# Local layers of a two-block transformer: the order of row transfers, value transfers and norm statistics within a round

## The diff under test

In SyncE's loop the three row transfers of tile r-5 are issued ahead of the two value transfers of tile r-1. In VectorE's loop the two copies of transposed probabilities come ahead of the norm's statistics, and both rotations come ahead of the norm itself.

```diff
@@ vector_b
+                if 0 <= r - 4 < N:
+                    turned(r - 4, 0)
+                    turned(r - 4, 1)
                 n = r - 5
                 if 0 <= n < N:
                     dv.wait_ge(ld_h[n % RH], h_in[n])
...
                     spread(hS[n % RH][:, :], stat[n % 4], f_eps)
-                if 0 <= r - 4 < N:
-                    turned(r - 4, 0)
-                    turned(r - 4, 1)
                 if 0 <= r - 1 < N:
                     rotate(r - 1, 0)
+                if 0 <= r - 1 < N:
+                    rotate(r - 1, 1)
                 n = r - 5
                 if 0 <= n < N:
                     dv.wait_ge(f_rstd, n + 1)
                     normal(nn[n % 2][:, :], hS[n % RH][:, :], stat[n % 4]).then_inc(f_n, 1)
-                if 0 <= r - 1 < N:
-                    rotate(r - 1, 1)
@@ sync_b
             for r in range(N + 5):
-                n = r - 1
-                if 0 <= n < N:
-                    j = TILES[n][2]
-                    i, i1 = n % RV, (n + 1) % RV
-                    sp.wait_ge(b_vc, n + 1)
-                    sp.wait_ge(b_o, max(n - RV + 2, 0))
-                    sync.dma_start(va[i][P - BLK:, :, :], vv[i][0:BLK, :, :]).then_inc(ld_va[i], 16)
-                    if j < TPB - 1:
-                        sync.dma_start(va[i1][0:WIN, :, :], vv[i][P - WIN:, :, :]).then_inc(ld_va[i1], 16)
                 n = r - 5
                 if 0 <= n < N:
                     b, l, j, t = tile(n)
...
                     if n < N - 1:
                         sync.dma_start(hS[i1][0:1, half:], x[P - 1:P, t, half:] if j < TPB - 1 else zrow[:, :]).then_inc(
                             ld_edge[n % RH], 16)
+                n = r - 1
+                if 0 <= n < N:
+                    j = TILES[n][2]
+                    i, i1 = n % RV, (n + 1) % RV
+                    sp.wait_ge(b_vc, n + 1)
+                    sp.wait_ge(b_o, max(n - RV + 2, 0))
+                    sync.dma_start(va[i][P - BLK:, :, :], vv[i][0:BLK, :, :]).then_inc(ld_va[i], 16)
+                    if j < TPB - 1:
+                        sync.dma_start(va[i1][0:WIN, :, :], vv[i][P - WIN:, :, :]).then_inc(ld_va[i1], 16)
```

## What the kernel has to compute

```python
def shift_token(t):                       # second half of the features comes from the row before
    t1, t2 = jnp.split(t, 2, axis=-1)
    t2 = jnp.pad(t2, ((0, 0), (1, 0), (0, 0)))[:, :-1]
    return jnp.concatenate([t1, t2], axis=-1)

def _layer(x, wqkv, qs, ksc, wo, lg, lb, w1, b1, w2, b2):
    h = shift_token(x)
    q, k, v = jnp.split(h @ wqkv, 3, axis=-1)          # to 8 heads of 64
    q, k = l2norm(q) * qs, l2norm(k) * ksc
    q, k = rotary_xpos(q, k)
    o = local_attention(q, k, v)                       # blocks of 64 queries, the block itself and the one before
    x = x + o @ wo
    h = shift_token(x)
    mu, var = h.mean(-1, keepdims=True), h.var(-1, keepdims=True)
    h = (h - mu) / jnp.sqrt(var + 1e-05) * lg + lb
    a, g = jnp.split(h @ w1 + b1, 2, axis=-1)
    return x + (a * jax.nn.gelu(g, approximate=False)) @ w2 + b2
```

## The kernel as it stood

| what | value |
|---|---|
| time, median of 3 runs | 1415.49 us (1414.63 to 1417.16) |
| the profiled execution's own time | 1418.1 us |
| its span in the profile | 1416.3 us |
| mean granted TensorE clock over the span | 0.965 of full speed |
| busy, share of the span: PE, DVE, ACT, POOL | 85%, 58%, 58%, 29% |
| local layers, 563 to 929 us: 26 rounds' row transfers | one round in about 14.6 us |
| window 701 to 759 us, 58 us: PE, DVE, ACT, POOL busy | 47.47, 39.81, 42.93, 38.51 us |
| granted clock in that window | 0.97 |

### One profiled run, no edit

How to read it: one execution, slowest core, us unless ns; L and a number is a source line. 1 busy time by engine, 2 the same in 40 slices (tenths; PEclk the granted TensorE clock), 3 DMA queues, 4 the chain that set the end, 5 groups by cost and what they waited for, 6 DMA issues and landing times.

```text
span 1416.3 us, 22767 instructions
## 1 busy us (share of the span) xinstructions
PE 1207.2 (85%) x8496; PEld 825.3 (58%) x8528; DVE 827.9 (58%) x1870; ACT 822.3 (58%) x1841; POOL 411.3 (29%) x391
## 2 busy tenths in 40 slices
PE   6999999999999868787877878876677778889997
PEld 3455554555555336665666656664455457777996
DVE  4867677787677176766767666674555534323313
ACT  2577777766766656776777777772332255433332
POOL 2310010120100077665666656662212100000001
PEclk8999999999999989999999999999899989999999
DMA  5300000000000011010010100102200000000000
GB/s 149 94 16 1 16 0 16 16 1 16 16 1 1 8 31 29 17 28 21 17 29 21 25 21 21 28 11 63 72 23 0 1 1 1 1 1 1 16 0 16
DMA packets 33501, 29.82 MB, mean 21 GB/s; under 512 B 15172, under 2 KB 26224, under 8 KB 33008
## 3 DMA queue, kind: packets, MB, share of 16 engines
q1 hardware_dynamic: 32960, 27.78, 7.7%
q10 hardware_dynamic: 432, 0.59, 0.1%
HBM read 13.15 MB, written 1.05 MB: 10 GB/s over the span
## 4 chain that ended last, share of the span: by engine, by line
PE 54%; DVE 16%; ACT 15%; DMA 8%; SPq 3%; issue 3%; POOL 1%; POOLq 0%; ACTq 0%; DVEq 0%
PE psum L252 9%; PE psum L227 9%; PE psum L1162 8%; DMA f_h<-x 7%; PE psum L236 7%; DVE a_mx L394 3%; ACT b_p L773 3%; DVE b_pT L876 2%; PE psum L1150 2%; PE psum L276 2%; ACT L761 2%; PE psum L686 2%; PE psum L1152 2%; PE psum L1151 2%; ACT c_p L1280 2%
## 5 line engine op out<-in xcount | busy, mean ns | idle before, releaser
L394 DVE TENSOR_REDUCE a_mx<-psum 128x1 f32<-128x1024 f32 x256 | 304.7, 1221 | 112.2 <-PE psum L252 112.1
L342 ACT ACTIVATE a_p<-psum 128x512 f32<-128x512 f32 x512 | 269.7, 603 | 117.6 <-PE psum L236 116.9
L252 PE MATMUL psum<-a_alone,a_q 128*128 128x512 f32 x512 | 221.0, 439 | 12.4 <-DVE a_mx L394 7.4
L236 PE MATMUL psum<-a_shifted,a_alone 128*128 128x512 f32 x512 | 200.4, 397 | 1.8 <-ACT a_p L342 1.8
L252 PEld LDWEIGHTS psum<-a_alone,a_q 128*128 128x128 f32 x512 | 96.1, 190 | 140.8 <-DVE a_mx L394 81.4
L773 ACT ACTIVATE b_p<-psum,b_mx,b_ss 128x128 f32<-128x128 f32 x256 | 113.9, 458 | 39.9 <-DVE b_mx L902 39.9
L227 PE MATMUL psum<-a_p,a_v 128*9 128x512 f32 x1024 | 133.8, 595 | 2.7 <-ACT a_oT L371 2.7
L1267 ACT ACTIVATE d_h<-psum 128x512 f32<-128x512 f32 x128 | 74.0, 598 | 105.3 <-PE psum L1152 101.1
L1162 PE MATMUL psum<-d_pj,d_h 128*128 128x128 f32 x1024 | 120.7, 276 | 8.3 <-ACT d_h L1267 8.3
L1162 PEld LDWEIGHTS psum<-d_pj,d_h 128*128 128x128 f32 x1024 | 117.9, 192 | 12.1 <-ACT d_h L1267 10.8
L236 PEld LDWEIGHTS psum<-a_shifted,a_alone 128*128 128x128 f32 x512 | 95.6, 188 | 31.0 <-ACT a_p L342 16.3
(11 more groups left out here) (195 smaller groups left out, 2365.5 us busy)
## 6 DMA issues: line engine op xcount, KB each, us to landing
b_va<-b_v SPq DMA_DIRECT2D x60, 128.0 KB, 2.3
a_alone<-a_k SPq DMA_DIRECT2D x32, 128.0 KB, 2.4
b_rot<-in_c_rot SPq DMA_DIRECT2D x2, 1024.0 KB, 6.6
d_fc_in<-in_fc_w SPq DMA_DIRECT2D x8, 256.0 KB, 2.7
d_pj<-in_proj_w SPq DMA_DIRECT2D x8, 256.0 KB, 5.2
b_wqkv<-in_wqkv SPq DMA_DIRECT2D x2, 768.0 KB
x<-in_x SPq DMA_DIRECT2D x4, 256.0 KB, 4.9
f_h<-x SPq DMA_DIRECT2D x32, 32.0 KB
```

The lines of the kernel that those rows point to most:

```text
L236: mm(out, alone[u // 2 % 2][:, hh, kt * P:(kt + 1) * P], shifted[u % 2][:, :], start=True, stop=True).then_inc(a_soon, 1)
L252: done = mm(out[i], qrows[G % 3][:, q0:q0 + P], alone[G % 2][:, hh, i * BANK:(i + 1) * BANK], start=True, stop=True)
L342: act.activation(probs[t % PROBS][:, :], out, ACTF.Exp, scale=1.0 / float(DH0) ** 0.5).then_inc(a_act, 1)
L394: vec.reduce_max(mx[u % 2][:, qt, hh:hh + 1], psum[:, 2 * (k % 2):2 * (k % 2) + 2, :].rearrange("p a k -> p (a k)"), AXX).then_inc(a_dve, 1)
```

## Forecast, written ahead of the run

Local-layer rounds of about 14.5 us were set by a loop through value copy, value transfers and row transfers. Saving 1.3 to 1.5 us in some 30 rounds gave 39 to 45 us; 38 off 1415.5 made 1377 us, range 1364 to 1393.

## On the chip

Run time went down by 3.2%.

| | before | after |
|---|---|---|
| time, median of 4 runs each, on one chip | 1416.13 us (1414.63 to 1417.16) | 1370.18 us (1369.05 to 1372.01) |
| ratio after to before | | 0.9678, 95% interval 0.9661 to 0.9694 |
| span of the profiled execution | 1416.3 us | 1370.2 us |
| from the first to the last start of a tile's row transfers (31 rounds) | 438.5 us | 391.8 us |
| median round, by those starts | 14.48 us | 12.83 us |

The account below looks back on a forecast made before the run.

Parts of the forecast that it names:

- The wait goes: Local layers: with row transfers issued first, about 2.7 us earlier, VectorE's wait for the rows, 68.2 us in 26 rounds, disappears.
- The value transfers come later: SyncE's queue in the local layers: value transfers land some 2 us later, but are used three rounds on.
- The terms of a round: Local layers: earlier first rotation, later norm and TensorE's vanished wait together make 1.3 to 1.5 us a round.
- The first rotation about 2.2 us earlier: VectorE in the local layers: the first rotation, needing ACT's square ready near 713.05, starts about 2.2 us earlier than 715.22.
- The norm some 1.25 us later behind the second rotation: VectorE: norm comes some 1.25 us later behind the second rotation, so TensorE's transpose of the normed rows gains 0.9 us.
- TensorE's wait of 0.59 us before the transposes of k goes: TensorE in the local layers: its 0.59 us wait before the transposes of k goes, both rotations being done by then.
- Rounds at a lower clock: Local-layer rounds at a lower clock, where TensorE's work is longer, win less; no separate size given.
- The way to the other side: Late norm makes statistics, norm, transpose and up projection the new loop; 30 rounds lose 0.3 us each, 1425 us; slower: 0.03.

## Review

### Why the prediction was right

The prediction was 1377 us, 1364 to 1393; measured were 1370.18 us.

**Main cause.** In the kernel before, each round of the local layers was closed by the row transfers: SyncE, which works through its instructions in order, issued them only after it had waited for ScalarE's value copy and issued two value transfers, and VectorE stood still 2.6 us a round for them. Issued first they start 2.7 us earlier in the round, right behind the residual sum (0.04 us and not 2.72 us after its end), and VectorE waits no more. With the order of the transfers changed alone the kernel took 1358.28 us (ratio 0.9575), and with VectorE's order changed alone 1396.11 us (0.9842). The whole change gives 0.9678, so VectorE's new order takes back about 1.0 point of what the transfers' order brings; with the norm alone put back between the rotations the kernel took 1355.07 us (0.9550).

**The wait goes: right.** VectorE's wait for the rows was 68.2 us in 26 rounds; after the change 0.4 us of it is left, in one round. The prediction let the rows land just as VectorE comes free, and so they did: by the 3.40 us of before they are there at 701.08, and VectorE's last work ahead of them ends at 701.07. That both parts of the delay were in series was shown too: with the rows issued first but behind the wait for the value copy, the round fell by 1.25 us and the ratio was 0.9747. The value transfers come later, as the prediction said, but by less than its 2 us: they are issued 0.84 us after the end of ScalarE's copy and not 0.02, and no engine is seen to wait for them.

The Trainium skill, "DMA: Bandwidth & Descriptors", section "Anatomy of one DMA — SWDGE (gpsimd) path", says that the issuing sequencer does any waiting on a semaphore before dispatch; the traces agree, since a wait and two issues that the rows had no use for held them for 2.72 us. The same section has about 2 us as the fixed cost of a transfer, on GpSimd's path; here, on SyncE's path, 3.40 to 3.44 us passed from the issue of the second row transfer to VectorE's release, and that is the number to reckon with.

**The terms of a round: right, one of them too small.** The prediction took three from the trace of before and made 1.3 to 1.5 us a round of them:

- The first rotation about 2.2 us earlier, since it would then wait for ScalarE's square. From the start of the projection of q to the first rotation it was 3.83 us (711.39 to 715.22) and is 1.70 us (701.79 to 703.49): 2.13 us. Right.
- The norm some 1.25 us later behind the second rotation. From the first rotation to the transpose of the normed rows it was 1.65 us (715.22 to 716.87) and is 2.92 us (690.65 to 693.57): 1.27 us. Right.
- TensorE's wait of 0.59 us before the transposes of k goes. It went, but the stretch from the transpose of the normed rows to the next projection of q fell from 9.00 us (673.12 to 682.12) to 8.22 us (693.57 to 701.79), by 0.78 us. This term was mis-sized by 0.19 us: the four transposes of k now overlap those of q, start to start 0.44 us instead of 1.19 us, while the wait shown is counted only from the modelled end of the transposes of q.

Together 2.13 less 1.27 plus 0.78 is 1.64 us a round, 14.48 to 12.84.

**Rounds at a lower clock: wrong.** The prediction took a few us off because such rounds, with TensorE's work longer in them, would win less. Before, TensorE's granted clock fell in eight of the 31 rounds. Seven of them took 15.25 to 15.63 us, 6.4 us in all above the median; the eighth took 14.77 us, where the three other rounds in the same place of their eight took 13.83 to 13.85. After the change, no window from 531 to 890 us shows a clock under 1.00. So these rounds didn't win less but about 0.9 us more each, some 7 us.

**How the sum came out near: in part luck.** The forecast was 30 rounds at 1.3 to 1.5 us, 39 to 45 us, less a few for the clock: 38 us. The row transfers' starts show 46.7 us, and not as 30 like rounds. The first 27 rounds became 49.7 us shorter. The last four, in which the pipeline empties, became 2.9 us longer; there the granted clock was 1.00 before and 0.93 after. An estimate for the 27 is 44.3 us, at 1.64 us each, and 7 us for the clock; the 2 us that this is too much weren't taken apart. So the round's gain was forecast too small and the clock's term with the wrong sign, but three rounds too many were counted and the loss at the end left out. These errors partly cancel.

**The way to the other side.** The prediction gave 0.03 to a slower kernel, in which the late norm becomes the new loop and each round loses 0.3 us net. The late norm does cost something: with the norm alone put back between the rotations a round is 0.48 us shorter. But that is a part of the gain given back, not a net loss.

### What to carry to other kernels

Look at what stands ahead of a transfer in the queue of its issuing engine: here two transfers that were needed three rounds later, and a wait for their data, held back the one that closed the loop, and one block of lines moved brought 4.2%. When two reorderings come together, time each alone: the one of VectorE was worth 1.6% while the rows were late, and cost about 1% once they were early. Look also at the order in which the next engine takes what an engine makes: TensorE's order had the normed rows before the rotated k, and with the norm before the second rotation the ratio was 0.9550, with it behind 0.9678.

### What the runs showed of the hardware

TensorE's granted clock fell in about every fourth round of the kernel before, from 1.00 to 0.50 (2.4 to 1.2 GHz), for 3 to 4 us. One such round in the timeline and in the windows view of the kernel before (timeline: start us, us, engine, line, instruction; windows: window, length, busy us of PE, PEld, DVE, ACT, POOL, granted clock, DMA share, GB/s):

```profile
597.55 0.34 PE L686 MATMUL psum<-b_pT,b_va 128*64 128x64 f32 x4 [2.06 <-DVE b_pT L876]
```

```profile
595.00:596.00 1.00, 0.49 (x2) 0.00 (x0) 0.45 (x2) 0.74 (x3) 0.00 (x0) 1.00 0.01 3
596.00:597.00 1.00, 0.00 (x0) 0.00 (x0) 0.97 (x4) 0.42 (x3) 0.54 (x1) 1.00 0.00 0
597.00:598.00 1.00, 0.45 (x15) 0.48 (x17) 1.00 (x3) 0.00 (x0) 0.00 (x0) 1.00 0.00 0
...
599.00:600.00 1.00, 1.00 (x5) 0.91 (x5) 1.00 (x3) 1.00 (x4) 1.00 (x1) 0.50 0.00 0
...
601.00:602.00 1.00, 1.00 (x6) 1.00 (x6) 0.86 (x3) 1.00 (x4) 0.54 (x1) 0.50 0.08 16
```

TensorE had stood idle for 2.06 us before the value products; a little later the clock was at half, while it was busy again, and the four transposes of q took 1.06 us instead of 0.60. The kernel before and the one with VectorE's order alone have a TensorE idle stretch in nearly every round, of 2.0 us (50.7 us in 26) and 2.2 us (62.3 us in 28) on average, and such drops in some rounds. From 575 to 890 us neither the whole change (idle for 1.55 us a round, 1.65 at most) nor the other three runs (mostly under 1 us) show a drop.

That the shorter idle time is what keeps the clock up is read from these traces side by side; no run changed it alone, and one place speaks against so plain a rule. As the pipeline empties, in the last rounds, the clock falls in the changed kernel too, behind two waits of TensorE of only 0.88 and 0.86 us:

```profile
896.84 0.33 PE L702 MATMUL psum<-ident,f_n 128*128 128x128 f32 x1 [0.86 <-DVE f_n L857]
```

```profile
897.00:898.00 1.00, 1.00 (x7) 1.00 (x7) 0.76 (x3) 1.00 (x6) 0.00 (x0) 0.56 0.00 0
```

Over the whole span the mean granted clock hardly moved (0.965 to 0.967). What the drops cost is plainer: between the first and the last start of a tile's row transfers TensorE was busy for 353.3 us before and 340.6 us after. The eight drops before can account for most of that: by their windows' clock of 0.89 each held about 3.3 us at half the clock, so an estimate is 8 times 1.7, or 13 us, of longer work, of which the drops at the end of the changed kernel give some 3 us back.

The Trainium skill, "TensorE: Matmul & The Clock Gate", section "HAM oscillation — how this bites in real kernels", tells of kernels that wait for data between bursts of matmuls and are thrown back to the lower clock again and again; the trace of the kernel before agrees in that the clock fell again and again in a loop with a wait in it. But the waits of that section's example are longer than the 2.06 us here, and its clock falls in every pass; here it fell in eight of 31 rounds.
